# A graph network on one core: the attention logits of the edges move from TensorE to VectorE

## The chip, the core and the metric

The kernel runs on one core of a Trainium2 chip. The metric is the device time of one execution in microseconds (us). Five engines work side by side and meet at semaphores: TensorE (PE in the profile, its weight loads PEld), VectorE (DVE), ScalarE (ACT), GpSimd (POOL) and SyncE (SP), which here only issues transfers. Each engine takes its instructions in the order in which the program writes them.

## The reference

There are 50000 nodes with 128 features, and 50000 edges sorted by their target node. Two graph layers follow each other. The first is an attention layer with 4 heads of 32 features each, and it is the one that the change touches:

```python
xl = (x @ Wl).reshape(n, H, C)
xr = (x @ Wr).reshape(n, H, C)
m = xl[src] + xr[dst]
e = jax.nn.leaky_relu(m, NEG_SLOPE)          # 0.2
logits = jnp.einsum('ehc,hc->eh', e, att)
amax = jax.ops.segment_max(logits, dst, num_segments=n)
ex = jnp.exp(logits - amax[dst])
denom = jax.ops.segment_sum(ex, dst, num_segments=n)
out = jax.ops.segment_sum(alpha[:, :, None] * xl[src], dst, num_segments=n)
```

`src` and `dst` hold the edges and also one loop from each node to itself; `alpha` is `ex / denom[dst]`. A norm over all nodes, an ELU, a residual and a layer norm follow. The second layer is a relational one (4 basis matrices, two rounds), again with a residual and a layer norm.

## The kernel before

The program is a row of stages, and all engines meet at the end of each. The change touches stage 1 alone, and a wait of TensorE ahead of it.

Stage 1 cuts the edges into 4 chains (`CHAINS`) of 100 rows (`ROWS`) with 125 edges each. In row `i` one tile of each chain is worked on, so a row is 4 tiles of up to 126 slots. At the same time the nodes themselves go by in 98 quads (`QUADS`) of 4 tiles, for the loops from a node to itself. What a row is made of:

- POOL issues 8 gathers (L748), 4 of `x[src]` and 4 of `x[dst]`, one for each chain, into buffers that three rows share. It waits for TensorE only to hand back a buffer (`tx_ps`).
- TensorE turns the gathered rows (`turn_edges`, L857 and L859), multiplies them with `Wl` and `Wr` (`project_edges`, L869 to L872), makes the logits (`logits`, L898 and L899), sums per target node (`compact`, L919), turns the maxima back (`turn_back`, L905 and L906), and does the quad of nodes in between (`turn_own` L879, `project_own` L888 and L889).
- ScalarE copies what TensorE leaves in PSUM into SBUF. For the edges it writes `xl[src] + xr[dst]` twice: once as `Relu` with scale 0.8 (L1148), once as a copy with scale 0.2 (L1149). Their sum is the leaky ReLU.
- The logits of the edges are 8 matmuls in a row: for each chain, `att_heads` (a 128x16 matrix that holds `att` in 4 columns of that chain) times each of the two ScalarE results, all added up in one bank, `logit_t`, 16 x 128. They come out with the edges along the free axis, as the maxima want them.
- VectorE makes the slot matrix (L1572), the running maxima (`maxima`, L1586 to L1593), the logits of the nodes' own loops (`attend`: L1562 leaky ReLU, L1564 times `att`, L1566 sum), the weighted rows (`values`, L1602 to L1613) and, every fourth row, the one-hot edge types (L1622).

Several small operands of VectorE in this stage lie in PSUM: `att_ps`, `lane_ps` and `rel_ps` are copies made once, `logit_t`, `gain` and `gain_top` are written there by TensorE or ScalarE. In the profile such an operand is called `bank`, one in SBUF has its own name or `work`. The slot matrix of the two relational rounds (L1868) is the same instruction as L1572, but reads `lane` from SBUF.

On each engine the order of a row is written out in a loop over `i`. TensorE's reads: `turn_edges(i + 1)`, `logits(i - 1)`, `project_edges(i)`, `turn_own(i)`, `compact(i - 2)`, `turn_back(i - 1)`, `project_own(i - 1)`, `weigh(i)`. VectorE's: `slot_matrix(i - 1)`, `maxima(i - 1)`, `attend` of the nodes, `values(i - 1)`, `hot_types(i)`.

Ahead of stage 1, VectorE puts the edge indices into `slots`, TensorE turns them (L835), ScalarE copies them out (L1129), and then the first gather can go. The constant weights come in by 11 transfers that SyncE issues (`weights_in`); TensorE waits for them behind its index transposes.

Of the kernel before, what the change touches and what calls it, by code (L numbers as in the profile page):

```python
# [7 lines left out]
ALU = mybir.AluOpType  # L8
# [3 lines left out]
P = 128  # L12
# [139 lines left out]
def gnn_kernel(nc, x, src, dst, etype, Wl, Wr, att, bias_conv, gn_weight, gn_bias, gn_mean_scale,  # L152
               basis, comp, loop_w, bias, out):
    ctx = ExitStack()
    with ctx:
# [49 lines left out]
        drop_t = sb("drop_t", [CHAINS * H, 3, P])  # L205
        run_max = sb("run_max", [CHAINS * H, P])
        seg_max = sb("seg_max", [CHAINS * H, 2, P])
        exp_arg = sb("exp_arg", [CHAINS * H, 2, P])
        att_c = sb("att_c", [D, 1])
        att_heads = sb("att_heads", [D, CHAINS, CHAINS * H])  # L210
# [51 lines left out]
        def tiles_of(k, tiles=NT, width=D):  # L262
# [25 lines left out]
        tx_ps, xs_cp, xd_cp, pj_ps, l_cp, m_cp = (  # L288
            sem("tx_ps"), sem("xs_cp"), sem("xd_cp"), sem("pj_ps"), sem("l_cp"), sem("m_cp"))
        lg_ps, arg_ok, tb_ps, ex_ok, v_ok, es_ok, ec_ps, ec_cp = (  # L290
            sem("lg_ps"), sem("arg_ok"), sem("tb_ps"), sem("ex_ok"), sem("v_ok"), sem("es_ok"),
            sem("ec_ps"), sem("ec_cp"))
        heads_ok = sem("heads_ok")
# [78 lines left out]

        att_ps, lane_ps, rel_ps = psum[7][:, 0:D], psum[7][:, D:D + P], psum[7][:, D + P:D + P + RELS]
        logit_t = psum[4][0:CHAINS * H, 0:P]
        gain, gain_top = psum[5][:, 384:384 + CHAINS * H], psum[5][:, 448:448 + CHAINS * H]
# [99 lines left out]
        def _(sp):  # L475
# [18 lines left out]
            sp.dma_start(att_c[:, :], att.rearrange("h (c o) -> (h c) o", o=1), allow_slow_non_contiguous=True).then_inc(weights_in, 16)  # L494
# [333 lines left out]
        def _(pe):  # L828
            pe.wait_ge(consts, 12)

            A, B, LEFT, BOTH, SMALL, HOT = (psum[k] for k in (0, 1, 2, 3, 4, 6))
# [13 lines left out]
            pe.wait_ge(weights_in, 16 * 11)  # L845
# [62 lines left out]
            def compact(i):  # L908
# [4 lines left out]
                if (i + 2) % 4 == 2:  # L913
                    pe.wait_ge(hot_cp, (i + 2) // 4 + 1)
                if (i + 2) % 4 == 3 and i + 2 < ROWS:
                    pe.wait_ge(coef_cp, (i + 2) // 4 + 1)
# [6 lines left out]
            def weigh(i):  # L923
                n = i // 4
                if i % 4 in (1, 2) and i >= 2:
                    pe.wait_ge(ec_cp, i - 1)
# [15 lines left out]
            for i in range(ROWS + 2):  # L942
                if i + 1 < ROWS:
                    turn_edges(i + 1)
                if 1 <= i <= ROWS:
                    logits(i - 1)
# [176 lines left out]
        def _(act):  # L1123
            st = Steps(act, act_steps)

            A, B, LEFT, BOTH, SMALL, HOT = (psum[k] for k in (0, 1, 2, 3, 4, 6))
# [14 lines left out]
            def edges_projected(i):  # L1141
# [4 lines left out]
                if i >= 2:  # L1146
                    act.wait_ge(lg_ps, i - 1)
                act.activation(flat(8, i % 2), BOTH[:, :], ACT.Relu, scale=1.0 - SLOPE)  # L1148
                act.activation(flat(14, i % 2), BOTH[:, :], ACT.Copy, scale=SLOPE).then_inc(m_cp, 1)  # L1149
# [14 lines left out]

            def gains(i):
                act.wait_ge(tb_ps, i + 1)
                if i:
                    act.wait_ge(v_ok, i)
                n = CHAINS * H
                act.activation(gain_top, SMALL[:, P + n:P + 2 * n], ACT.Copy)  # L1170
                act.activation(gain, SMALL[:, P:P + n], ACT.Exp).then_inc(ex_ok, 1)  # L1171
# [24 lines left out]
            for i in range(ROWS + 2):  # L1196
                if i + 1 < ROWS:
                    edges_turned(i + 1)
                if i < ROWS:
# [194 lines left out]
        def _(dve):  # L1394
# [72 lines left out]
            dve.wait_ge(weights_in, 16 * 11)  # L1467
# [84 lines left out]
            st.did(dve.memset(att_heads[:, :, :], 0.0))  # L1552
            st.wait()
            for c in range(CHAINS):
                for h in range(H):
                    rows = slice(h * C, (h + 1) * C)
                    last = dve.tensor_copy(att_heads[rows, c, c * H + h:c * H + h + 1], att_c[rows, :])
            last.then_inc(heads_ok, 1)

            def attend(m, m_quad, to, ok):  # L1560
# [3 lines left out]
                st.did(dve.tensor_tensor(m_quad, m_quad, over_tiles(att_ps, P, 4), ALU.mult))  # L1564
# [429 lines left out]
```

## Time and profile before

| What | Value |
|---|---|
| Three executions | 3520.67, 3525.09 and 3525.70 us; median 3525.09 us |
| The profiled execution | 3525.09 us, span from first to last instruction 3523.2 us |
| Gathers of stage 1 (L748) | 800, from 18.25 us to 1044.66 us of the span |
| Busy over the span | PE 87%, DVE 68%, POOL 61%, ACT 52% |
| Granted TensorE clock | 0.958 of full over the span, 0.98 in stage 1 |

A row of a timeline reads: start in us from the start of the span, us that it took, engine, line, operation, output<-inputs, shape, count, and in brackets how long the engine was idle before it and what ended that. "issue" means that the engine waited for nothing that the profile shows. Each float32 matmul of the program shows as two MATMUL records.

### The profile page before, as it was taken

The numbers are of one execution on the slowest core, as the hardware profiler recorded it, in microseconds if no ns is written. First come the engines' busy times: TensorE is split into PE (matmuls) and PEld (weight loads), VectorE is DVE, ScalarE is ACT, GpSimd is POOL, SyncE is SP. The second block draws the span as 40 slices with busy tenths as digits, with TensorE's granted clock in tenths as the row PEclk, the third lists the DMA queues.
The fourth block names the chain that finished last, engine by engine and source line by source line (L and its number), as shares of the span: only waits on it lengthen the run. The fifth ranks groups of instructions, "written<-read, shape, count | busy, mean of one in ns | idle before, by whom it ended". The sixth has DMA issues, their size and how long they took to land. (4 is left out here: it accounts for less than half of the span.)

```text
span 3523.2 us, 65964 instructions
## 1 busy us (share of the span) xinstructions
PE 3061.5 (87%) x17551; PEld 2170.5 (62%) x17551; DVE 2378.3 (68%) x7747; ACT 1846.4 (52%) x4346; POOL 2158.5 (61%) x2605
## 2 busy tenths in 40 slices
PE   4999999999994888788779999969979999967775
PEld 3887777777773555577645555558845555545554
DVE  3665556555554999777767777734447777758887
ACT  2554455444442444599846666524436666635554
POOL 6777777777760222388867777612257777726666
PEclk9999999999996999899989999989989999989998
DMA  4555555555543888588623333369933333359896
GB/s 93 135 139 130 126 135 135 130 132 132 128 121 103 242 247 243 192 269 270 228 78 104 104 103 105 97 216 297 293 120 104 104 104 104 104 156 290 279 284 199
DMA packets 647765, 579.29 MB, mean 164 GB/s; under 512 B 74467, under 2 KB 534628, under 8 KB 647396
## 3 DMA queue, kind: packets, MB, share of 16 engines
q1 hardware_dynamic: 494580, 335.02, 32.5%
q0 software_dynamic: 82688, 207.65, 21.1%
q10 hardware_dynamic: 70128, 32.39, 3.4%
q8 instruction: 147, 2.41, 0.3%
q14 instruction: 222, 1.82, 0.2%
HBM read 366.34 MB, written 208.43 MB: 163 GB/s over the span
## 5 line engine op out<-in xcount | busy, mean ns | idle before, releaser
L1879 DVE SCALAR_TENSOR_TENSOR work<-bank,coef,work 128x128 f32<-128x128 f32 x2400 | 674.9, 344 | 239.9 <-ACT work L1314 235.4
L1045 PE MATMUL bank<-basis_s,work 128*128 128x512 f32 x1600 | 755.8, 595 | 1.5 <-ACT work L1307 1.5
L748 POOL DMA_INDIRECT work<-in_x_dram,slot_src x400 | 390.7, 977 | 130.0 <-issue 129.4
L748 POOL DMA_INDIRECT work<-in_x_dram,slot_dst x400 | 392.2, 980 | 121.9 <-issue 121.9
L797 POOL DMA_INDIRECT work<-x_d,slot_src x400 | 382.1, 955 | 131.8 <-issue 121.6
L797 POOL DMA_INDIRECT work<-h_d,slot_src x400 | 382.0, 955 | 132.0 <-issue 121.6
L1314 ACT ACTIVATE work<-bank,coef 128x128 f32<-128x128 f32 x800 | 293.9, 367 | 226.3 <-PE bank L1045 226.3
L1045 PEld LDWEIGHTS bank<-basis_s,work 128*128 128x128 f32 x1600 | 274.5, 191 | 196.7 <-issue 192.8
L1091 PE MATMUL bank<-work,loop_s 128*128 128x512 f32 x392 | 214.9, 631 | 72.7 <-ACT work L1355 72.7
L762 POOL DMA_DIRECT2D conv_d<-work x99 | 73.8, 750 | 324.8 <-DVE work L1768 315.5
L1056 PEld LDWEIGHTS bank<-work 128*126 128x126 f32 x1600 | 207.7, 189 | 101.6 <-issue 100.9
L1097 PEld LDWEIGHTS bank<-work 128*128 128x128 f32 x1552 | 208.6, 195 | 95.9 <-issue 95.9
L1145 ACT ACTIVATE work<-bank 128x512 f32<-128x512 f32 x100 | 59.7, 597 | 369.8 <-PE bank L872 365.8
L1036 PEld LDWEIGHTS bank<-ident,work 128*128 128x128 f32 x800 | 84.9, 142 | 223.1 <-DMA work<-x_d,slot_src 90.2
L1602 DVE TENSOR_TENSOR work<-work,bank 128x512 f32<-128x512 f32 x100 | 68.8, 688 | 225.1 <-ACT bank L1171 141.8
L1355 ACT ACTIVATE work<-bank 128x512 f32<-128x512 f32 x196 | 114.8, 585 | 196.6 <-issue 115.3
L1056 PE MATMUL bank<-work 128*126 128x128 f32 x1600 | 209.7, 274 | 5.5 <-ACT work L1320 3.2
L816 POOL DMA_DIRECT2D h_d<-work x99 | 53.7, 543 | 256.1 <-DVE work L1911 256.0
L1097 PE MATMUL bank<-work 128*128 128x128 f32 x1552 | 208.9, 279 | 0.0
L1017 PE MATMUL bank<-work,ident 128*128 128x128 f32 (+1 forms) x782 | 162.0, 289 | 44.9 <-DVE work L1829 44.6
L1036 PE MATMUL bank<-ident,work 128*128 128x128 f32 x800 | 132.4, 288 | 60.6 <-DMA work<-x_d,slot_src 29.2
L982 PE MATMUL bank<-work,ones 128*128 128x512 f32 x392 | 179.7, 603 | 3.5 <-ACT work L1239 3.5
(279 smaller groups left out, 7458.3 us busy)
## 6 DMA issues: line engine op xcount, KB each, us to landing
w_d<-work SPq DMA_DIRECT2D x800, 62.5 KB
work<-in_x_dram SPq DMA_DIRECT2D x194, 256.0 KB, 3.1
work<-x_d SPq DMA_DIRECT2D x194, 256.0 KB, 3.9
w_d<-work SPq DMA_DIRECT2D x400, 66.9 KB
work<-w_d SPq DMA_DIRECT2D x398, 64.0 KB, 3.2
work<-w_d ACTq DMA_DIRECT2D x390, 64.0 KB, 3.3
xl_d<-work SPq DMA_DIRECT2D x97, 256.0 KB
work<-xl_d SPq DMA_DIRECT2D x97, 256.0 KB, 3.7
```

The lines of the kernel that those rows point to most:

```text
L748: pool.indirect_dma_start(quad(k, i % 3)[:, c, :], None, x, bass.IndirectOffsetOnAxis(ap=table[:, a:a + 1], axis=0)).then_inc(e_in[i % 3], 16)
L797: pool.indirect_dma_start(quad(0, i % 3)[:, c, :], None, (x1_d, h1_d)[l], bass.IndirectOffsetOnAxis(ap=slot_src[:, a:a + 1], axis=0)).then ...
L982: last = pe.matmul(psum[b][:, 0:whole * D], ones[:, :], rows[:, 0:whole, :].rearrange("p t d -> p (t d)"), start=False, stop=False, skip_g ...
L1017: pe.matmul(to[0:rows, at], ident[0:rows, 0:rows], skip_rows(q)[0:rows, t, :], start=True, stop=False)
L1036: last = pe.transpose(psum[0][:, c * P:(c + 1) * P], quad(0, i % 3)[:, c, :], ident[:, :])
L1045: pe.matmul(psum[YBANKS[k % 5]][:, :], quad(1, i % 2)[:, c, :], basis_s[:, l, :, :].rearrange("k b n -> k (b n)"), start=True, stop=True). ...
L1056: last = pe.matmul(psum[5 + c // per_bank][0:SLOTS, o:o + width], quad(4, i % 3, SLOTS)[:, c, :], quad(2, i % 3, width)[:, c, :], start=Tr ...
L1091: pe.matmul(to[:, 0:m], loop_s[:, l, :], work[7][:, (q % 2) * 512:(q % 2) * 512 + m], start=True, stop=False, skip_group_check=True)
L1097: last = pe.matmul(at, packed(q, D)[:, t, :], sel.rearrange("r (t p) -> r t p", t=4), start=False, stop=t == n - 1, skip_group_check=True)
L1314: act.activation(quad(2, i % 3, width)[:, c, 0:D], psum[YBANKS[k % 5]][:, 0:D], ACT.Copy, scale=coef[:, i, l, c, 0:1]).then_inc(r["first"], 1)
L1355: act.activation(work[7][:, (q % 2) * 512:(q % 2) * 512 + m], psum[q % 2][:, 0:m], ACT.Copy).then_inc(r["nt_cp"], 1)
L1879: ins = dve.scalar_tensor_tensor(o, psum[YBANKS[k % 5]][:, b * D:(b + 1) * D], coef[:, i, l, c, b:b + 1], o, ALU.mult, ALU.add)
```

## The change

The logits of the edges are no longer made by TensorE. ScalarE copies `xl[src] + xr[dst]` out of PSUM once, without a slope, and VectorE runs `attend` on it, as it does for the nodes: leaky ReLU, times `att`, sum over each head. The result, `logit`, has the edges on the partitions, so TensorE turns it (`turn_logits`, one transpose) and ScalarE copies it out (`logits_turned`) before `maxima` can use it. Three things go with it. All the small operands of VectorE that lay in PSUM now lie in SBUF (`att_b`, `lane`, `rel_id`, `logit_t`, `gain`, `gain_top`, the last three in two buffers). The sum `xl[src] + xr[dst]` is built by 8 matmuls of 128 columns, where it was 2 of 512. The transfer of `att_c` is gone, so `weights_in` counts to 10 transfers, and TensorE waits for them ahead of its first index transposes. The one-hot bank moves from 6 to 7, and the waits that shared bank 6 go.

```diff
-            sp.dma_start(att_c[:, :], att.rearrange("h (c o) -> (h c) o", o=1), allow_slow_non_contiguous=True).then_inc(weights_in, 16)
...
             pe.wait_ge(consts, 12)
+            pe.wait_ge(weights_in, 16 * 10)
 
-            A, B, LEFT, BOTH, SMALL, HOT = (psum[k] for k in (0, 1, 2, 3, 4, 6))
+            A, B, LEFT, BOTH, SMALL, HOT = (psum[k] for k in (0, 1, 2, 3, 4, 7))
...
-            pe.wait_ge(weights_in, 16 * 11)
...
-                both = slice(i % 2 * 512, (i % 2 + 1) * 512)
-                pe.matmul(BOTH[:, :], w_lr[:, 0:D], work[5][:, both], start=True, stop=False)
-                pe.matmul(BOTH[:, :], w_lr[:, D:2 * D], work[6][:, both], start=False, stop=True)
                 for c in range(CHAINS):
-                    last = pe.matmul(LEFT[:, c * P:(c + 1) * P], quad(5, i % 2)[:, c, :], w_lr[:, 0:D], start=True, stop=True)
+                    at = slice(c * P, (c + 1) * P)
+                    xs, xd = quad(5, i % 2)[:, c, :], quad(6, i % 2)[:, c, :]
+                    pe.matmul(LEFT[:, at], xs, w_lr[:, 0:D], start=True, stop=True)
+                    pe.matmul(BOTH[:, at], xs, w_lr[:, 0:D], start=True, stop=False)
+                    last = pe.matmul(BOTH[:, at], xd, w_lr[:, D:2 * D], start=False, stop=True)
...
-            def logits(i):
-                pe.wait_ge(m_cp, i + 1)
-                pe.wait_ge(heads_ok, 1)
+            def turn_logits(i):
+                pe.wait_ge(lg_ok, i + 1)
                 if i:
                     pe.wait_ge(ex_ok, i)
-                for c in range(CHAINS):
-                    pe.matmul(logit_t, att_heads[:, c, :], quad(8, i % 2)[:, c, :], start=c == 0, stop=False)
-                    last = pe.matmul(logit_t, att_heads[:, c, :], quad(14, i % 2)[:, c, :], start=False, stop=c == CHAINS - 1)
-                last.then_inc(lg_ps, 1)
+                pe.transpose(SMALL[0:CHAINS * H, 0:P], logit[:, i % 2, :], ident[:, :]).then_inc(tg_ps, 1)
...
-                act.activation(flat(8, i % 2), BOTH[:, :], ACT.Relu, scale=1.0 - SLOPE)
-                act.activation(flat(14, i % 2), BOTH[:, :], ACT.Copy, scale=SLOPE).then_inc(m_cp, 1)
+                act.activation(flat(8, i % 2), BOTH[:, :], ACT.Copy).then_inc(m_cp, 1)
...
+            def logits_turned(i):
+                act.wait_ge(tg_ps, i + 1)
+                if i >= 2:
+                    act.wait_ge(arg_ok, i - 1)
+                act.activation(logit_t[:, i % 2, :], SMALL[0:CHAINS * H, 0:P], ACT.Copy).then_inc(tg_cp, 1)
...
-            st.did(dve.tensor_copy(att_ps, att_b[:, :]))
-            st.did(dve.tensor_copy(lane_ps, lane[:, :]))
-            st.did(dve.tensor_copy(rel_ps, rel_id[:, :]))
...
-                st.did(dve.tensor_tensor(m_quad, m_quad, over_tiles(att_ps, P, 4), ALU.mult))
+                st.did(dve.tensor_tensor(m_quad, m_quad, over_tiles(att_b[:, :], P, 4), ALU.mult))
...
-                dve.tensor_tensor(pick[:, :, 1:SLOTS], lane_ps[:, 1:SLOTS].unsqueeze(1).to_broadcast([P, CHAINS, TE]),
+                dve.tensor_tensor(pick[:, :, 1:SLOTS], lane[:, 1:SLOTS].unsqueeze(1).to_broadcast([P, CHAINS, TE]),
...
+                if i < ROWS:
+                    dve.wait_ge(m_cp, i + 1)
+                    if i >= 2:
+                        dve.wait_ge(tg_ps, i - 1)
+                    attend(flat(8, i % 2), quad(8, i % 2), logit[:, i % 2, :].rearrange("p (t h) -> p t h", h=H), lg_ok)
```

VectorE in the middle of stage 1, one row of edges, before (line, operation, output<-inputs, shape of the output; `bank` is PSUM):

```order
L1593 TENSOR_TENSOR exp_arg<-bank,seg_max 16x126
L1562 SCALAR_TENSOR_TENSOR work<-work 128x512
L1564 TENSOR_TENSOR work<-work,bank 128x512
L1566 TENSOR_REDUCE self_logit<-work 128x16
L1602 TENSOR_TENSOR work<-work,bank 128x4x128
L1603 COPY work<-bank 128x4x4
L1604 TENSOR_TENSOR work<-bank,slot_last 128x4x4
L1607 COPY work<-slot_node 128x4
L1612 TENSOR_TENSOR work<-work,bank 1x4x128
L1613 TENSOR_TENSOR work<-work,bank 1x4x4
L1572 TENSOR_TENSOR work<-bank,slot_row 128x4x125
```

The same place after, with the new line numbers (L1545, L1547 and L1549 are the lines of `attend`, L1585 to L1596 those of `values`, L1555 that of the slot matrix):

```order
L1576 TENSOR_TENSOR exp_arg<-logit_t,seg_max 16x126
L1545 SCALAR_TENSOR_TENSOR work<-work 128x512
L1547 TENSOR_TENSOR work<-work,att_b 128x512
L1549 TENSOR_REDUCE self_logit<-work 128x16
L1545 SCALAR_TENSOR_TENSOR work<-work 128x512
L1547 TENSOR_TENSOR work<-work,att_b 128x512
L1549 TENSOR_REDUCE logit<-work 128x16
L1585 TENSOR_TENSOR work<-work,gain 128x4x128
L1586 COPY work<-gain 128x4x4
L1587 TENSOR_TENSOR work<-gain_top,slot_last 128x4x4
L1590 COPY work<-slot_node 128x4
L1595 TENSOR_TENSOR work<-work,gain 1x4x128
```

A second `attend` stands between that of the nodes and `values`, and no instruction of the row reads a bank any more.

TensorE in a row of edges before, from the second half of `turn_edges` to the projection of the left side (a matmul of the program is one row here):

```order
L859 MATMUL bank<-ident,work 128x128 x4
L898 MATMUL bank<-work,att_heads 16x128
L899 MATMUL bank<-work,att_heads 16x128
L898 MATMUL bank<-work,att_heads 16x128
L899 MATMUL bank<-work,att_heads 16x128
L898 MATMUL bank<-work,att_heads 16x128
L899 MATMUL bank<-work,att_heads 16x128
L898 MATMUL bank<-work,att_heads 16x128
L899 MATMUL bank<-work,att_heads 16x128
L869 MATMUL bank<-work,w_lr 128x512
L870 MATMUL bank<-work,w_lr 128x512
L872 MATMUL bank<-w_lr,work 128x128 x4
```

The same place after, where L867 to L869 are the three matmuls of one chain:

```order
L855 MATMUL bank<-ident,work 128x128 x4
L893 MATMUL bank<-ident,logit 16x128
L867 MATMUL bank<-w_lr,work 128x128
L868 MATMUL bank<-w_lr,work 128x128
L869 MATMUL bank<-w_lr,work 128x128
L867 MATMUL bank<-w_lr,work 128x128
L868 MATMUL bank<-w_lr,work 128x128
L869 MATMUL bank<-w_lr,work 128x128
```

One transpose stands for 8 matmuls, and two more such groups of three follow.

TensorE at the head of the program before, with the semaphores that each row waits for:

```order
L835 MATMUL bank<-ident,slots 128x100 [waits idx_ok,consts]
L835 MATMUL bank<-ident,slots 128x100 x7
L838 MATMUL bank<-chain_f,before_row 100x4 [waits row_ok]
L839 MATMUL bank<-chain_f,ones 128x4
L843 MATMUL bank<-ident,slots 128x100 [waits slot_ok]
L843 MATMUL bank<-ident,slots 128x100 x19
L857 MATMUL bank<-ident,work 128x128 [waits comp_in,slot_cp,e_in0,pos_ok,weights_in]
```

And after:

```order
L832 MATMUL bank<-ident,slots 128x100 [waits idx_ok,weights_in,consts]
L832 MATMUL bank<-ident,slots 128x100 x7
L835 MATMUL bank<-chain_f,before_row 100x4 [waits row_ok]
L836 MATMUL bank<-chain_f,ones 128x4
L840 MATMUL bank<-ident,slots 128x100 [waits slot_ok]
L840 MATMUL bank<-ident,slots 128x100 x19
L853 MATMUL bank<-ident,work 128x128 [waits comp_in,e_in0,slot_cp,pos_ok]
```

The wait for the weights has moved from the first `turn_edges` to the transposes that the first gather depends on.

## Rows read from the trace of the kernel before

**Rows 1.** Lines view, gathers of stage 1: count | busy us, mean ns | idle before.

```profile
L748 POOL DMA_INDIRECT work<-in_x_dram,slot_dst x400 | 392.2, 980 | 121.9 <-issue 121.9
L748 POOL DMA_INDIRECT work<-in_x_dram,slot_src x400 | 390.7, 977 | 130.0 <-issue 129.4 <-PE bank L859 0.6
```

**Rows 2.** View of the one line L748 (durations in ns: least/median/most).

```profile
L748 POOL DMA_INDIRECT work<-in_x_dram,slot_dst x400: 940/944/1604, 19.8 to 1043.7; - x134
```

**Rows 3.** Windows view of the middle of stage 1: each engine's busy us.

```profile
core 0: us, PE busy (x) PEld busy (x) DVE busy (x) ACT busy (x) POOL busy (x), PEclk, DMA share, GB/s
200.00:1000.00 800.00, 759.43 (x5401) 616.25 (x5400) 468.39 (x1336) 395.68 (x977) 609.82 (x625) 0.98 0.53 131
```

**Rows 4.** Timelines of stage 1: gathers beside VectorE, the long ones and ordinary ones.

```profile
106.75 1.50 POOL L748 DMA_INDIRECT work<-in_x_dram,slot_dst  x1 [0.30 <-issue]
106.77 0.67 DVE L1562 SCALAR_TENSOR_TENSOR work<-work 128x512 f32<-128x512 f32 x1
...
212.99 0.67 DVE L1562 SCALAR_TENSOR_TENSOR work<-work 128x512 f32<-128x512 f32 x1
213.24 1.24 POOL L748 DMA_INDIRECT work<-in_x_dram,slot_src  x1 [0.30 <-issue]
...
497.26 0.67 DVE L1562 SCALAR_TENSOR_TENSOR work<-work 128x512 f32<-128x512 f32 x1
497.82 0.95 POOL L748 DMA_INDIRECT work<-in_x_dram,slot_src  x1 [0.30 <-issue]
...
501.56 0.94 POOL L748 DMA_INDIRECT work<-in_x_dram,slot_dst  x1 [0.30 <-issue]
501.59 0.69 DVE L1602 TENSOR_TENSOR work<-work,bank 128x512 f32<-128x512 f32 x1 [2.22 <-ACT bank L1171]
```

**Rows 5.** Timeline of the first relational round, where the slot matrix reads SBUF twice.

```profile
1785.23 0.67 DVE L1868 TENSOR_TENSOR work<-lane,slot_row 128x500 f32<-128x500 f32 x1
1785.29 1.43 POOL L797 DMA_INDIRECT work<-x_d,slot_src  x1 [0.30 <-issue]
```

**Rows 6.** View of the one line L1562, durations in ns.

```profile
L1562 DVE SCALAR_TENSOR_TENSOR work<-work x98: 668/669/671, 78.0 to 1061.1; 128x512 f32<-128x512 f32 x98
```

**Rows 7.** Lines view of VectorE, 200 to 1000 us.

```profile
L1564 DVE TENSOR_TENSOR work<-work,bank 128x512 f32<-128x512 f32 x78 | 53.7, 688 | 2.7
L1566 DVE TENSOR_REDUCE self_logit<-work 128x16 f32<-128x512 f32 x78 | 53.5, 686 | 2.7
```

**Rows 8.** Timeline of stage 1: logits and projection on TensorE.

```profile
500.49 0.46 PE L888 MATMUL bank<-w_lr,work 128*128 128x128 f32 x2 [0.16 <-ACT work L1149]
...
503.31 0.39 PE L898 MATMUL bank<-work,att_heads 128*16 128x128 f32 x2
505.16 1.12 PE L869 MATMUL bank<-work,w_lr 128*128 128x512 f32 x2
507.88 0.60 PE L879 MATMUL bank<-ident,work 128*128 128x128 f32 x4
...
509.80 0.46 PE L888 MATMUL bank<-w_lr,work 128*128 128x128 f32 x2 [0.16 <-ACT work L1149]
511.65 0.60 PE L932 MATMUL bank<-ident,work 128*128 128x128 f32 x4
```

**Rows 9.** Windows around a wait of TensorE for data, columns as in Rows 3.

```profile
512.20:514.70 2.50, 0.05 (x1) 0.00 (x0) 1.19 (x4) 1.23 (x3) 1.89 (x3) 1.00 0.60 116
514.99:518.41 3.42, 3.42 (x18) 2.49 (x17) 0.00 (x0) 1.09 (x2) 2.50 (x4) 0.50 0.21 55
```

**Rows 10.** Timeline of the head of the program.

```profile
13.02 1.57 PE L835 MATMUL bank<-ident,slots 100*128 100x100 f32 x8 [13.02 <-DVEq L1466]
14.62 0.50 ACT L1129 ACTIVATE slot_dst<-bank 128x400 int32<-128x400 f32 x1 [0.16 <-PE bank L835]
17.63 0.42 DVE L1474 CAST tile_f<-raw 100x500 f32<-100x500 int32 x1 [4.81 <-DMA loop_s<-in_L_gnn_loop_w_dram]
18.25 1.29 POOL L748 DMA_INDIRECT work<-in_x_dram,slot_src  x1 [8.40 <-issue]
```

More of the change, by code:

```diff
@@ L205, in gnn_kernel @@
         drop_t = sb("drop_t", [CHAINS * H, 3, P])
+        logit = sb("logit", [P, 2, CHAINS * H])
+        logit_t = sb("logit_t", [CHAINS * H, 2, P])
         run_max = sb("run_max", [CHAINS * H, P])
@@ L208, in gnn_kernel @@
         exp_arg = sb("exp_arg", [CHAINS * H, 2, P])
-        att_c = sb("att_c", [D, 1])
-        att_heads = sb("att_heads", [D, CHAINS, CHAINS * H])
+        gain = sb("gain", [P, 2, CHAINS * H])
+        gain_top = sb("gain_top", [P, 2, CHAINS * H])
         join = sb("join", [1, 8, H])
@@ L287, in gnn_kernel @@
             [sem(f"ew_out{c}") for c in range(CHAINS)])
[L288 to L291, printed above, removed]
+        tx_ps, xs_cp, xd_cp, pj_ps, l_cp, m_cp, lg_ok = (
+            sem("tx_ps"), sem("xs_cp"), sem("xd_cp"), sem("pj_ps"), sem("l_cp"), sem("m_cp"), sem("lg_ok"))
+        tg_ps, tg_cp, arg_ok, tb_ps, ex_ok, v_ok, es_ok, ec_ps, ec_cp = (
+            sem("tg_ps"), sem("tg_cp"), sem("arg_ok"), sem("tb_ps"), sem("ex_ok"), sem("v_ok"), sem("es_ok"),
             sem("ec_ps"), sem("ec_cp"))
-        heads_ok = sem("heads_ok")
         qt_ps, qt_cp, qp_ps, ql_cp, qm_cp, ql_ok = (
@@ L912, in compact @@
                     pe.wait_ge(ec_cp, i)
[L913 to L916, printed above, removed]
                 for c in range(CHAINS):
@@ L945, in _ @@
                 if 1 <= i <= ROWS:
-                    logits(i - 1)
+                    turn_logits(i - 1)
                 if i < ROWS:
@@ L1124, in _ @@
             st = Steps(act, act_steps)
-            A, B, LEFT, BOTH, SMALL, HOT = (psum[k] for k in (0, 1, 2, 3, 4, 6))
+            A, B, LEFT, BOTH, SMALL, HOT = (psum[k] for k in (0, 1, 2, 3, 4, 7))
             for k in range(7):
@@ L1146, in edges_projected @@
                 if i >= 2:
-                    act.wait_ge(lg_ps, i - 1)
-                act.activation(flat(8, i % 2), BOTH[:, :], ACT.Relu, scale=1.0 - SLOPE)
-                act.activation(flat(14, i % 2), BOTH[:, :], ACT.Copy, scale=SLOPE).then_inc(m_cp, 1)
+                    act.wait_ge(lg_ok, i - 1)
+                act.activation(flat(8, i % 2), BOTH[:, :], ACT.Copy).then_inc(m_cp, 1)
             def own_turned(q):
@@ L1163, in own_projected @@
                 act.activation(flat(12, q % 2), BOTH[:, :], ACT.Copy).then_inc(qm_cp, 1)
+            def logits_turned(i):
[3 more added lines that the diff above has]
+                act.activation(logit_t[:, i % 2, :], SMALL[0:CHAINS * H, 0:P], ACT.Copy).then_inc(tg_cp, 1)
             def gains(i):
                 act.wait_ge(tb_ps, i + 1)
-                if i:
-                    act.wait_ge(v_ok, i)
+                if i >= 2:
+                    act.wait_ge(v_ok, i - 1)
                 n = CHAINS * H
-                act.activation(gain_top, SMALL[:, P + n:P + 2 * n], ACT.Copy)
-                act.activation(gain, SMALL[:, P:P + n], ACT.Exp).then_inc(ex_ok, 1)
+                act.activation(gain_top[:, i % 2, :], SMALL[:, P + n:P + 2 * n], ACT.Copy)
+                act.activation(gain[:, i % 2, :], SMALL[:, P:P + n], ACT.Exp).then_inc(ex_ok, 1)
             def compacted(i):
@@ L1198, in _ @@
                     edges_turned(i + 1)
+                if 1 <= i <= ROWS:
+                    logits_turned(i - 1)
                 if i < ROWS:
@@ L1547, in by_head @@
                 return a.rearrange("p t (h c) -> p t h c", h=H)
-            st.did(dve.tensor_copy(att_ps, att_b[:, :]))
-            st.did(dve.tensor_copy(lane_ps, lane[:, :]))
-            st.did(dve.tensor_copy(rel_ps, rel_id[:, :]))
[L1552 to L1558, printed above, removed]
             def attend(m, m_quad, to, ok):
@@ L1578, in maxima @@
                 k = i % 2
-                lg, arg, seg, gap = logit_t, exp_arg[:, k, :], seg_max[:, k, :], drop_t[:, i % 3, :]
+                lg, arg, seg, gap = logit_t[:, k, :], exp_arg[:, k, :], seg_max[:, k, :], drop_t[:, i % 3, :]
                 carried = seg_max[:, 1 - k, TE:TE + 1]
-                dve.wait_ge(lg_ps, i + 1)
+                dve.wait_ge(tg_cp, i + 1)
                 dve.wait_ge(drop_in[i % 3], 16 * (i // 3 + 1))
```

14 lines of the change are left out of this document (5 added, 9 removed).

## The prediction

> **What bounds the kernel now.** The change lies in stage 1, so I read the page for that stage's engines, then the windows view, then the lines of each engine, then timelines of single rows. In the windows view TensorE looks like the bound: 759 of 800 us busy [rows 3]. It isn't. POOL issues 800 gathers between 18.25 and 1044.66 us, busy 392.2 + 390.7 = 782.9 us, and all its idle time is "issue", 251.9 us, of which 8.4 stand before the first gather [rows 1, 10]; the other 243.5 us are 0.305 us between any two. 782.9 + 243.5 = 1026.4 us is the whole stretch. POOL never waits for TensorE in it but for 0.6 us. So a row of edges lasts as long as its 8 gathers, 10.26 us, and whoever wants to move stage 1 must move the gathers.
>
> **What makes a gather long.** The median gather takes 0.944 us, the longest 1.604 [rows 2], and the means are 0.977 and 0.980 [rows 1]. 800 x 0.944 = 755.2, so 27.7 us are on top. The timelines show where they come from [rows 4]. A gather that starts 0.02 us before L1562 takes 1.50 us, one that starts 0.25 us after it takes 1.24, one that starts 0.56 us after it takes 0.95. In each case the gather goes on 0.55 us after the start of L1562, as if it had stood still until then. L1562 reads `work` from SBUF for both of its inputs. A gather that starts 0.03 us before L1602, which is as long but reads a bank and `work`, takes 0.94. The slot matrix of the relational round reads SBUF twice and a gather beside it takes 1.43 [rows 5]. So, by these rows: a gather is held by a VectorE instruction with two SBUF inputs, and not by one that reads PSUM for one of them. VectorE isn't held in turn: L1562 takes 668 to 671 ns in all 98 cases [rows 6].
>
> The longest hold is 1.604 - 0.944 = 0.66 us, so an instruction of 512 elements catches every gather whose start falls into a window of 0.66 us, and holds it for 0.33 us on average. With 8 gathers in a row of T us, starting at any phase, one such instruction costs 8 x 0.66 x 0.33 / T = 1.74 / T us a row. For before that is 0.17 us x 98 = 17 us, and about 1 us more for the scan L1590, a quarter as wide. The trace has 27.7. So the two meet 1.5 times as often as by chance.
>
> **The change, part by part.**
>
> *The operands that leave PSUM, and the second `attend`.* After it, seven instructions of a row with some 500 elements have both inputs in SBUF, where it was one: leaky ReLU and product of `attend`, twice (4), the product in `values` (L1602), the same for the carried row (L1612), the slot matrix (L1572). Short ones join: the two scans and the subtraction of `maxima` (126 elements), a one-hot instruction each row on average, two products of 16 columns; together I put them at half a wide one, 0.9 / T. Sum 7 x 1.74 + 0.9 = 13.1 / T. A gather that isn't held takes 0.944 + 0.305 = 1.249 us, eight of them 9.99. The row follows from T = 9.99 + 13.1 / T: T = 11.16 us, 1.17 us a row held, 117 us for the stage. Against 27.7 before: **+89 us**.
>
> Bounds. If only the new leaky ReLU holds and products don't, it is 1.74 / 10.3 x 100 = +17 us. If the seven meet the gathers 1.5 times as often as by chance, as the one does now, 19.7 / T gives T = 11.7 and +141. If a gather can't slip in between a leaky ReLU and its product, which follow each other at once, each pair is one window of 0.66 + 0.70 = 1.36 us and costs 8 x 1.36 x 0.68 = 7.4 / T; then 2 x 7.4 + 3 x 1.74 + 0.9 = 20.9 / T, T = 11.76 and +149. If whole runs of VectorE act as one window, T passes 13 us and the loss 300. I take +89: seven windows spread over the row even out what one window's fixed place does, and nothing in the rows shows a gather held for more than one instruction.
>
> The Trainium skill, "SBUF — State Buffer", section "Who interferes with whom", has a sentence that speaks against this price: a `tensor_tensor` is said not to stall DMA issue, since it takes only the read side of the shared pair and descriptor generation needs the write side (marked there as inferred). By it the products would cost nothing. The same section says that a VectorE instruction with two SBUF inputs contends with a GpSimd instruction that reads SBUF. L1868 is such a product and its gather took 1.43 us [rows 5], so the trace goes with the second sentence.
>
> *VectorE's work.* It is busy 468.4 of 800 us, 6.0 us a row [rows 3]. The second `attend` adds 0.67 + 0.69 + 0.69 [rows 6, 7] and two gaps, 2.1 us: 8.1 us a row, below the 9.99 of unheld gathers. The gathers hide it. If they didn't, it would cost nothing still, until something else adds 3 us. Behind the new wait for `m_cp` stand `values` and the next slot matrix, and TensorE's `compact` waits for `values`, two rows later.
>
> *TensorE.* It loses 8 matmuls, 503.31 to 505.16, 1.85 us, and gets one transpose, some 0.2. The projection takes 505.16 to 507.88, 2.72 us now; as 12 matmuls of 128 columns, at the pace of `project_own` (8 in 1.85 us, 509.80 to 511.65), 2.8 us [rows 8]. From 9.3 us a row at full clock (509.80 less 500.49, the same place a row earlier) it falls to 7.7. Nothing waits for that, so it saves 0. ScalarE gets a short copy for a long one.
>
> *The path of one row.* Turned edges 0.9, transpose 0.35, projection 2.9, ScalarE 1.1, `attend` 2.1, `values` 1.9, slot matrix 0.8: 10 us if nothing overlapped, and still under 11.16.
>
> *The head.* TensorE's index transposes started at 13.02; now they wait for the last weights, which land at 17.63 (VectorE stands before L1474 for them). The copies of ScalarE and the first gather hang on it, so the gathers start up to 4.6 us later, less some 0.2 for the one transfer gone. The first gather came 3.1 us after ScalarE's second copy ended at 15.12 [rows 10]; if that gap belongs to POOL and not to the copy, it hides most, and 1.5 remains. I take **+4.4**. The 20 small VectorE instructions that made `att_heads` and the PSUM copies go too, behind gathers: 0.
>
> *The tail.* After the last gather two rows pass through the engines alone, each with `attend`, transpose and copy (2.1 + 0.35 + 0.3) for 8 matmuls and a ScalarE copy (1.85 + 0.5): **+1**.
>
> *Sum.* 89 + 4.4 + 1 = 94 us on the profiled execution's 3525.1 us (span 3523.2 and 1.9 around it), which is the median of the runs too: **3620 us**, +2.7%.
>
> **The rivals.**
>
> *A: the gathers aren't held by the products, and the time stays or falls.* Then POOL goes on as now and only the head moves: 3525 + 4.4 = 3530, +0.1%. Should the one meeting that exists also fall out of step, up to 27.7 us come back: 3502. What decides is whether gathers beside the product with `att_b` stay at 0.944. For it: the page's sentence above. Against it: L1868.
>
> *B: pairs or runs act as one window*: +149 + 5 = 3679, or more, up to 3830. For it: a product follows its leaky ReLU within 0.03 us. Against it: no row.
>
> *C: the engines' own chain becomes the bound.* TensorE idles more, and after 2.5 idle us its granted clock was 0.50 for 3.42 us [rows 9], the lower level, 1.2 GHz. One such stretch a row makes 7.7 + 1.7 = 9.4 us, under 11.16. At half clock for more than 45% of the time it becomes the bound; all the time, 15.4 us a row, 3525 + 514 = about 4040. Half way to that, 13 us a row, 3800. Against it: the mean clock of 0.98 over 800 us [rows 3] is 16 us lost, some 9 such stretches in 78 rows; every row would need more than one.
>
> *D: only leaky ReLUs hold.* 3525 + 17 + 5 = 3547.
>
> **How the numbers follow.** Forecast 70%, A 7% (faster 3, same 4), B 10%, C 8%, D 5%. A measurement of this kernel tells 0.2%, 7 us, from no change. Faster 0.03, same 0.04, slower 0.93. The forecast's own range, from meetings a little under chance to the 1.5 times, is 3590 to 3666; B's first price widens it to 3690, and part of D and of rarer meetings to 3575.
>
> **What would show it.** In the profile after: POOL still without a wait but "issue" in stage 1, median gather 0.944, mean about 1.09, 117 us on top of 755; long ones beside L1545, L1547, L1585, L1595, L1555. The row at 11.2 us. VectorE 8.1 us busy a row, with waits left. TensorE idle for data in most rows, clock well under 0.98 without effect. The first gather at 22.6. The other stages unmoved. It is wrong if L748's successor waits for TensorE (C), or if its mean stays under 1.0 (A, D) or passes 1.2 (B).

## The result, and the profile after

The changed kernel takes 3583.93 us (median of 4 executions, 3573.18 to 3585.95); the kernel before, run beside it, 3524.40 us. The ratio is 1.0165, with a 95% interval of 1.0142 to 1.0186. By the ratio the kernel became slower by 58 us (59.5 us lie between the medians); the prediction said 95 us slower, 3620 us, with a range of 3575 to 3690 us.

The profiled execution took 3583.6 us. The gathers of stage 1, now line L744, in the lines view (count | busy us, mean ns | idle before), and in the view of the one line (least/median/most, ns). They answer to [rows 1, 2]:

```profile
L744 POOL DMA_INDIRECT work<-in_x_dram,slot_src x400 | 423.4, 1059 | 130.9 <-issue 121.6 <-ACT slot_dst L1116 9.2
L744 POOL DMA_INDIRECT work<-in_x_dram,slot_dst x400 | 417.8, 1045 | 122.0 <-issue 122.0
...
L744 POOL DMA_INDIRECT work<-in_x_dram,slot_src x400: 941/947/1642, 18.9 to 1101.3; - x134
L744 POOL DMA_INDIRECT work<-in_x_dram,slot_dst x400: 941/947/1653, 20.5 to 1102.5; - x134
```

The idle time between the gathers is the same as before, 0.305 us each, and POOL waits for no engine once it has begun. The busy time went from 782.9 to 841.2 us: 58.3 us, and 58.5 us lie between the two profiled executions (3525.1 and 3583.6): it is the whole loss. The median is 0.947, 3 ns more than before; the mean rose to 1.05. The windows view of the same 800 us as [rows 3]:

```profile
core 0: us, PE busy (x) PEld busy (x) DVE busy (x) ACT busy (x) POOL busy (x), PEclk, DMA share, GB/s
200.00:1000.00 800.00, 639.50 (x4870) 612.31 (x4869) 581.63 (x1473) 350.95 (x923) 620.10 (x591) 0.90 0.50 124
```

TensorE, which had looked like the bound with 759 us, is down to 640, its clock to 0.90, and VectorE is up from 468 to 582 us. Neither shows in the time. A timeline of one row of edges in the changed kernel, POOL and VectorE only (L1585 and L1595 are `values`, L1555 the slot matrix, L1569 to L1576 `maxima`, L1545 to L1549 `attend`), shows what does:

```profile
600.68 0.95 POOL L744 DMA_INDIRECT work<-in_x_dram,slot_src  x1 [0.30 <-issue]
600.92 0.68 DVE L1585 TENSOR_TENSOR work<-work,gain 128x512 f32<-128x512 f32 x1
...
601.88 0.68 DVE L1595 TENSOR_TENSOR work<-work,gain 1x512 f32<-1x512 f32 x1
601.94 1.45 POOL L744 DMA_INDIRECT work<-in_x_dram,slot_dst  x1 [0.30 <-issue]
602.49 0.15 DVE L1596 TENSOR_TENSOR work<-work,gain 1x16 f32<-1x16 f32 x1
602.79 0.68 DVE L1555 TENSOR_TENSOR work<-lane,slot_row 128x500 f32<-128x500 f32 x1
603.39 0.17 DVE L1557 COPY work<-slot_open 128x4 f32<-128x4 f32 x1
603.69 0.94 POOL L744 DMA_INDIRECT work<-in_x_dram,slot_src  x1 [0.31 <-issue]
...
606.33 0.14 DVE L1569 COPY run_max<-seg_max 16x1 f32<-16x1 f32 x1 [2.78 <-ACT logit_t L1155]
...
607.39 0.28 DVE L1576 TENSOR_TENSOR exp_arg<-logit_t,seg_max 16x126 f32<-16x126 f32 x1
607.44 1.65 POOL L744 DMA_INDIRECT work<-in_x_dram,slot_dst  x1 [0.30 <-issue]
607.60 0.67 DVE L1545 SCALAR_TENSOR_TENSOR work<-work 128x512 f32<-128x512 f32 x1
608.31 0.69 DVE L1547 TENSOR_TENSOR work<-work,att_b 128x512 f32<-128x512 f32 x1
609.04 0.69 DVE L1549 TENSOR_REDUCE self_logit<-work 128x16 f32<-128x512 f32 x1
609.40 0.95 POOL L744 DMA_INDIRECT work<-in_x_dram,slot_src  x1 [0.30 <-issue]
```

The gather at 601.94 starts 0.06 us after L1595 and takes 1.45 us, 0.51 too long; that at 607.44, 0.16 us ahead of L1545, takes 1.65, 0.71 too long. In the kernel before, the same `values` instructions read `gain` from a bank and held nothing. There 160 gathers start from 0.05 to 0.5 us after the start of one of the wide instructions that read a bank (L1564, L1572, L1602, L1612), and none of them is longer than the median by over 6 ns. One of them, from that kernel's timeline:

```profile
502.56 0.68 DVE L1612 TENSOR_TENSOR work<-work,bank 1x512 f32<-1x512 f32 x1
...
502.81 0.95 POOL L748 DMA_INDIRECT work<-in_x_dram,slot_src  x1 [0.30 <-issue]
```

The timeline of the changed kernel shows a second thing: a gather that has been let go comes back 1.25 us after that moment. After L1595 it comes back at 603.69, when the slot matrix (602.79) has read its operands. After L1545 it comes back at 609.40, when the product L1547 (608.31) has. One hold carries the next gather past the next instruction that could hold it.

### The profile page after: what moved, and what is told of

Its sections match the earlier page's. It is cut to its first block and busy times, and to the rows that moved or that the text cites. A ratio compares the mean times of both kernels' runs of the same rounds, so it can differ in the third digit from the quotient of the medians.

```text
span 3581.8 us, 65764 instructions
## 1 busy us (share of the span) xinstructions
PE 2957.1 (83%) x17251; PEld 2212.4 (62%) x17251; DVE 2565.8 (72%) x8027; ACT 1815.4 (51%) x4346; POOL 2222.8 (62%) x2605
## 5 line engine op out<-in xcount | busy, mean ns | idle before, releaser
L744 POOL DMA_INDIRECT work<-in_x_dram,slot_src x400 | 423.4, 1059 | 130.9 <-issue 121.6
L744 POOL DMA_INDIRECT work<-in_x_dram,slot_dst x400 | 417.8, 1045 | 122.0 <-issue 122.0
L853 PE MATMUL bank<-ident,work 128*128 128x128 f32 x400 | 80.5, 336 | 223.1 <-DMA work<-in_x_dram,slot_dst 221.7
L1023 PEld LDWEIGHTS bank<-ident,work 128*128 128x128 f32 x800 | 84.9, 142 | 227.7 <-DMA work<-x_d,slot_src 91.6
L853 PEld LDWEIGHTS bank<-ident,work 128*128 128x128 f32 x400 | 53.6, 168 | 236.4 <-DMA work<-in_x_dram,slot_dst 232.7
L1023 PE MATMUL bank<-ident,work 128*128 128x128 f32 x800 | 132.1, 288 | 65.0 <-DMA work<-x_d,slot_src 29.6
```

Source lines behind the costliest of these rows:

```text
L744: pool.indirect_dma_start(quad(k, i % 3)[:, c, :], None, x, bass.IndirectOffsetOnAxis(ap=table[:, a:a + 1], axis=0)).then_inc(e_in[i % 3], 16)
L853: pe.transpose(A[:, c * P:(c + 1) * P], quad(0, i % 3)[:, c, :], ident[:, :])
L1023: last = pe.transpose(psum[0][:, c * P:(c + 1) * P], quad(0, i % 3)[:, c, :], ident[:, :])
```

## The experiments

Two theories stood against each other. H: the stage is 999 us plus the holds, and the holds come from VectorE instructions with two SBUF inputs. R: the second `attend`, its 2 us of VectorE a row and the waits around it, costs the time. "Holds" below are the busy time of the 800 gathers less 800 x 0.944 = 755.2 us: 27.7 us in the kernel before, 86.0 in the changed one. Each kernel was timed beside the kernel before (medians 3519 to 3521 us), and each change of the time is given by its ratio.

**The operands alone.** The kernel before, with three of the PSUM copies read from SBUF.

```diff
-        att_ps, lane_ps, rel_ps = psum[7][:, 0:D], psum[7][:, D:D + P], psum[7][:, D + P:D + P + RELS]
+        att_ps, lane_ps, rel_ps = att_b[:, :], lane[:, :], rel_id[:, :]
```

> The kernel before, but the product with att, the slot matrix and the one-hot types read att_b, lane and rel_id from SBUF; the logits stay on TensorE, gain and logit_t in PSUM. Theory H (a gather stands still until a VectorE instruction with two SBUF inputs has read them, and the stage is 999 us plus these holds): three wide instructions a row can hold gathers instead of one; at random phase T = 9.99 + 5.6/T = 10.5 us a row, 53 us held, +25 us, about 3550 us, and gathers held beside the product and the slot matrix. Theory R (the second attend on VectorE, its 2 us a row and the wait of TensorE for it, costs the time; where operands lie does not matter): 3525 us, holds at 28 us.

Measured: ratio 1.0051 (1.0033 to 1.0068), +18 us, holds 49.8 us (in the rows below, 405.2 + 399.8 - 755.2). H said 53 us of holds and +25 us, which is just above the interval (+12 to +24 us). R, which said no change, is outside it. In this trace 26 gathers are held beside the product with `att_b` and 10 beside the slot matrix, 14.5 us together; the leaky ReLU, untouched by the edit, holds 32.4 us, where it held 24.0.

**The logits alone.** The kernel before, with `attend` for the edges on VectorE and one transpose, every small operand left in PSUM. This kernel left the projection as it was, with the features on the partitions, so its logits are not those of the reference; each instruction has the size and the waits that it should.

```diff
-                for c in range(CHAINS):
-                    pe.matmul(logit_t, att_heads[:, c, :], quad(8, i % 2)[:, c, :], start=c == 0, stop=False)
-                    last = pe.matmul(logit_t, att_heads[:, c, :], quad(14, i % 2)[:, c, :], start=False, stop=c == CHAINS - 1)
-                last.then_inc(lg_ps, 1)
+                pe.transpose(logit_t, logit[:, i % 2, :], ident[:, :]).then_inc(lg_ps, 1)
...
+                    attend(flat(8, i % 2), quad(8, i % 2), logit[:, i % 2, :].rearrange("p (t h) -> p t h", h=H), lg_ok)
```

> The kernel before, but with the logits of the edges made by VectorE as in the changed kernel (one ScalarE copy, attend, one transpose on TensorE); att, lane, rel_id, gain and the turned logits stay in PSUM. Theory H: two wide instructions a row can hold gathers (the leaky ReLUs); T = 9.99 + 3.8/T = 10.36, 37 us held, +10 us, 3535 us. Theory R: the whole of the loss, about 3584 us.

Measured: ratio 1.0005 (0.9995 to 1.0015), +2 us; holds 42.8 us. R's 59 us are out. H's +10 us is outside the interval too (-2 to +5 us), though its 37 us of holds are not far off.

**The same with the right projection**, the change's 12 matmuls of 128 columns added. It computes all that the reference asks for.

> As e2_logits_only, with the projection in 12 matmuls of 128 columns as in the changed kernel, so that the edges lie on the partitions as attend needs them: the whole algorithm of the change, with every small operand still in PSUM. H: two wide instructions hold (the two leaky ReLUs), about 40 us, +10 to +15 us over the kernel before. R: +59 us.

Measured: ratio 1.0012 (0.9995 to 1.0028), +4 us; holds 32.6 us. H's +10 to +15 us lie at the upper end of the interval (-2 to +10 us) and above it. So the change without the move of its small operands, and without the new wait at the head, costs 4 us of 58, and the measurement can't tell that from nothing.

**Gain alone.** The kernel before with `gain` and `gain_top` in SBUF.

```diff
-        gain, gain_top = psum[5][:, 384:384 + CHAINS * H], psum[5][:, 448:448 + CHAINS * H]
+        gain, gain_top = stat[:, 0, 0:CHAINS * H], stat[:, 1, 0:CHAINS * H]
```

> The kernel before with gain and gain_top in SBUF and nothing else: the product in values and its carried row read SBUF twice. H: three wide instructions a row can hold, by random phase 53 us held, +25 us; the changed kernel's own record, where the product held only 0.07 us at a time and the carried row up to 0.5, says 21 us of its 86 lie on these two, so +20 us, 3540 us. R: no change, 3520 us.

Measured: ratio 1.0059 (1.0040 to 1.0077), +21 us; holds 55.9 us. H said 53 us of holds and +20 to +25 us, R no change.

**A pause**, to move the instructions of VectorE against the gathers without adding two-input work.

```diff
+                dve.memset(work[15][:, 0:384], 0.0)
                 if 2 <= i <= QUADS + 1:
```

> The changed kernel with one memset of 384 columns (0.4 us, no SBUF input) on VectorE in each row, ahead of the attend of the nodes. H with random phase: holds stay at 86 us, time at 3584 us within 10. H with locked phase (the place of each instruction against the gathers is the same in every row): holds move by more than 15 us, up or down, and the time with them, with nothing else changed. R: each row 0.4 us longer, 3624 us.

Measured: ratio 1.0181 (1.0164 to 1.0198), +64 us; holds 96.6 us. The holds moved by 10.6 us: they did not stay at 86, as random phase would have it, and did not move by the 15 us that locked phase asked for, so this run doesn't decide between the two. It isn't R's 3624 us, which would be a ratio of 1.028. It isn't a clean pause either: in 36 places the leaky ReLU behind the memset held a gather for longer than anything in the changed kernel did, up to 1.06 us, see the end.

**Another order, the same work.** The changed kernel with the slot matrix behind `maxima`.

```diff
-                    slot_matrix(i - 1)
                     maxima(i - 1)
+                    slot_matrix(i - 1)
```

> The changed kernel with the slot matrix of VectorE moved behind maxima: the same instructions, the same work, another place in the row. Holds were 86 us. H at random phase: 86 us again within 5, time as the changed kernel's within 7 us. H at locked phase: the holds differ by more than 10 us, up or down, and the time moves with them. R (VectorE's work and waits cost the time): no change, as neither is on TensorE's path here.

Measured: ratio 1.0241 (1.0209 to 1.0272), +85 us, where the changed kernel has +58; holds 108.3 us against 86.0. Locked phase asked for a difference of over 10 us, random phase for less than 5, R for no change. Nothing was added, so the place of an instruction decides what it holds. But this is not phase alone: the longest hold is new too, and 50 of the gathers are held for longer than any in the changed kernel, 51.9 us in all. In the timeline of this kernel:

```profile
298.58 0.28 DVE L1576 TENSOR_TENSOR exp_arg<-logit_t,seg_max 16x126 f32<-16x126 f32 x1
298.65 2.29 POOL L744 DMA_INDIRECT work<-in_x_dram,slot_dst  x1 [0.30 <-issue]
298.78 0.66 DVE L1555 TENSOR_TENSOR work<-lane,slot_row 128x500 f32<-128x500 f32 x1
299.37 0.15 DVE L1557 COPY work<-slot_open 128x4 f32<-128x4 f32 x1
299.44 0.67 DVE L1545 SCALAR_TENSOR_TENSOR work<-work 128x512 f32<-128x512 f32 x1
300.15 0.69 DVE L1547 TENSOR_TENSOR work<-work,att_b 128x512 f32<-128x512 f32 x1
```

The gather takes 2.29 us, 1.35 too long: it goes on 0.55 us after the start of L1545, not after that of L1555. Each instruction from the subtraction L1576 to L1545 starts before the one ahead of it has ended (L1545 at 299.44, L1557's end at 299.52): the waits that the program has between them were already met, and the four held as one. Behind L1545, VectorE waits for that instruction's own result, from 300.11 to 300.15, and the hold doesn't reach across that: the gather went on at 299.99, 0.55 us after L1545's start.

**The last wide hold of the kernel before taken away.** The leaky ReLU of the nodes reads one input from the projection's bank.

```diff
+                    dve.scalar_tensor_tensor(flat(12, q % 2), psum[3][:, :], SLOPE, flat(12, q % 2), ALU.mult, ALU.max).then_inc(qr_ok, 1)
```

It stands between `slot_matrix` and `maxima`, and TensorE waits for `qr_ok` where it waited for `qm_cp`.

> The kernel before, but the leaky ReLU of the nodes takes one of its two inputs from the PSUM bank of the projection instead of the SBUF copy, and stands ahead of maxima; TensorE waits for it before it writes that bank again. H: the last wide instruction that held gathers is gone, holds fall from 28 to under 6 us, time 3525 - 24 = 3501 us. R: the work of VectorE is the same and TensorE has one more wait, 3525 us or a little more.

Measured: ratio 0.9926 (0.9910 to 0.9943), 26 us faster than before; holds 5.7 us. H said 24 us and under 6 us of holds; R said nothing would be gained.

**More of the same.** The running maximum in PSUM, and `lane` of both relational rounds in a bank that is free there.

```diff
+        run_max = psum[4][0:CHAINS * H, 256:256 + P]
...
+                lane_bank = psum[6][:, 0:P]
+                st.did(dve.tensor_copy(lane_bank, lane[:, :]))
```

> As e5_own_from_psum, with the running maximum of maxima in PSUM and the slot matrix of both relational rounds reading lane from a PSUM bank. H: holds of the attention stage from 5.7 to about 1 us, and of the 800 gathers of the relational rounds, 764 us busy against 755 unheld, some 9 us: 13 us below e5, about 3480 us. R: as e5.

Measured: ratio 0.9901 (0.9877 to 0.9926), 3486.5 us, 35 us faster than the kernel before: the fastest kernel of this study. Holds of stage 1 are 3.0 us, those of the first gathers beside VectorE's work at the head; H had said about 1, and 3480 us. The busy time of the relational gathers went from 764.1 us in the kernel before to 757.0.

**The change without any hold.** The right-projection kernel, with both leaky ReLUs reading the bank and the two edits of the kernel just told.

```diff
+                    pe.wait_ge(er_ok, i)
...
+                    dve.scalar_tensor_tensor(flat(8, i % 2), psum[3][:, :], SLOPE, flat(8, i % 2), ALU.mult, ALU.max).then_inc(er_ok, 1)
```

> The algorithm of the changed kernel (logits of the edges on VectorE, 12 small matmuls, a transpose) with every wide VectorE instruction reading at most one input from SBUF: both leaky ReLUs take one input from the projection's PSUM bank, the small operands lie in PSUM, as do the running maximum and the lane table of the relational rounds. H: no holds, so as fast as e10_best, 3486 us, within 10, though VectorE works 2 us more in each row. R: VectorE's work and the two new waits of TensorE on it cost 10 to 60 us over e10_best.

Measured: ratio 1.0426 (1.0408 to 1.0443), 3668 us. H's number failed here by 180 us, and R's, 10 to 60 us over the fastest kernel, too. In its waits view (who waited for whom: us, times, longest), between 200 and 1000 us:

```profile
PE bank L873 <- DVE work L1623: 188.2, 68, 3.9
POOL work L748 <- PE bank L859: 146.4, 66, 4.9
```

The holds are gone: the 800 gathers take 0.944 us in the mean. But TensorE now waits in every row for VectorE to read the bank, 2.8 us each, and POOL waits for TensorE to hand back a buffer. By these waits the engines' own chain is the bound, at 11.6 us a row (gathers from 17.8 to 1182.0 us): a hold traded for a longer wait. Which of the new waits is to blame is read from the view; no run takes one away alone. It does not speak against H for the changed kernel, where POOL has no such wait. It says that H's "999 us plus holds" is a floor which holds only while the chain stays below it.

**The head.** The changed kernel with the wait for the weights where it was.

```diff
-            pe.wait_ge(weights_in, 16 * 10)
...
+            pe.wait_ge(weights_in, 16 * 10)
             pe.wait_ge(pos_ok, 1)
```

> The changed kernel with TensorE's wait for the weights back behind the index transposes. If the wait costs what the prediction put on it, the first gather starts 4.4 us sooner than at 18.86. If POOL can't start before about 18.2 us in any case (in the kernel before it stood idle for 3.1 us after its last visible input), it starts at about 18.2 and the time changes by 0.6 us, which no round can tell.

Measured: the transposes begin at 12.97 us, the first gather at 17.50, against 16.45 and 18.86 in the changed kernel. So the wait costs 1.4 us of the 3.5 by which it delays the transposes; neither of the two expected starts, 14.5 and 18.2 us, was met. The ratio, 1.0168 (1.0147 to 1.0188), can't tell it. Timelines of the head, first of the changed kernel:

```profile
16.45 1.57 PE L832 MATMUL bank<-ident,slots 100*128 100x100 f32 x8 [16.45 <-DMA loop_s<-in_L_gnn_loop_w_dram]
18.05 0.51 ACT L1116 ACTIVATE slot_dst<-bank 128x400 int32<-128x400 f32 x1 [0.16 <-PE bank L832]
18.86 1.30 POOL L744 DMA_INDIRECT work<-in_x_dram,slot_src  x1 [9.20 <-ACT slot_dst L1116]
```

And of the kernel with the wait put back:

```profile
12.97 1.57 PE L831 MATMUL bank<-ident,slots 100*128 100x100 f32 x8 [12.97 <-DVEq L1460]
14.57 0.50 ACT L1116 ACTIVATE slot_dst<-bank 128x400 int32<-128x400 f32 x1 [0.16 <-PE bank L831]
17.50 1.29 POOL L744 DMA_INDIRECT work<-in_x_dram,slot_src  x1 [7.71 <-issue]
```

The gathers of four kernels, for the sums above; in this order: operands alone, gain alone, the right projection, and the fastest kernel.

```profile
L748 POOL DMA_INDIRECT work<-in_x_dram,slot_src x400 | 405.2, 1013 | 129.4 <-issue 129.4
L748 POOL DMA_INDIRECT work<-in_x_dram,slot_dst x400 | 399.8, 1000 | 121.9 <-issue 121.9
```

```profile
L748 POOL DMA_INDIRECT work<-in_x_dram,slot_dst x400 | 410.5, 1026 | 122.0 <-issue 122.0
L748 POOL DMA_INDIRECT work<-in_x_dram,slot_src x400 | 400.6, 1002 | 129.7 <-issue 129.4 <-PE bank L859 0.3
```

```profile
L748 POOL DMA_INDIRECT work<-in_x_dram,slot_src x400 | 394.7, 987 | 129.4 <-issue 129.4
L748 POOL DMA_INDIRECT work<-in_x_dram,slot_dst x400 | 393.1, 983 | 121.9 <-issue 121.9
```

```profile
L748 POOL DMA_INDIRECT work<-in_x_dram,slot_src x400 | 379.5, 949 | 129.8 <-issue 129.2 <-PE bank L859 0.6
L748 POOL DMA_INDIRECT work<-in_x_dram,slot_dst x400 | 378.7, 947 | 122.0 <-issue 122.0
...
L797 POOL DMA_INDIRECT work<-x_d,slot_src x400 | 378.5, 946 | 131.9 <-issue 121.7 <-POOLq L354 10.2
L797 POOL DMA_INDIRECT work<-h_d,slot_src x400 | 378.5, 946 | 132.0 <-issue 121.7 <-POOLq L354 10.3
```

All kernels side by side, as differences from the kernel before (holds 27.7 us; for those whose gathers are not shown, the holds come from the same lines of their traces):

| Kernel | Holds, us | Holds against before | Time against before |
|---|---|---|---|
| fastest kernel | 3.0 | -25 | -35 |
| own leaky ReLU from the bank | 5.7 | -22 | -26 |
| logits on VectorE, right projection | 32.6 | +5 | +4 |
| logits on VectorE alone | 42.8 | +15 | +2 |
| operands alone | 49.8 | +22 | +18 |
| gain alone | 55.9 | +28 | +21 |
| changed, wait for the weights put back | 83.0 | +55 | +59 |
| the changed kernel | 86.0 | +58 | +58 |
| changed, with the pause | 96.6 | +69 | +64 |
| changed, slot matrix behind | 108.3 | +81 | +85 |
| the change without any hold | 0.0 | -28 | +150 |

Over a spread of 120 us the time follows the holds, but for the last kernel, where POOL waits. Within the profiled executions the rule is close: from the first gather's start to the last one's end it is 1026.4 us before, 1084.9 in the changed kernel, 1002.0 in the fastest, 1107.4 with the slot matrix behind, each within 0.4 us of 999 plus its holds. What comes behind the last gather varies more than most of these differences, from 2468 to 2480 us in all kernels but the last. The 10 us that the fastest kernel gains beyond its holds are in part the 7 us of the relational rounds. The kernel with the logits alone is 13 us off; the holds are those of its one profiled execution, 3534.6 us, while its ten executions run from 3515 to 3535.

## Why the prediction was right or wrong

*What bounds the kernel.* Right. POOL's gathers set stage 1, and TensorE's 95% did not: 120 us less work on it in 800 us brought nothing.

*What makes a gather long.* Right, and the part on which all else stood. Beside L1545, L1595 and L1555 a held gather goes on 0.55 us after the start of the instruction, as in [rows 4]. Putting operands into SBUF brought the holds, taking L1562's out ended them, and with them the time moved. One of the prediction's rows was no evidence, though, and its conclusion was right by luck there: the gather at 501.56 starts 0.03 us before L1602, and, as the next paragraph shows, it would not have been held with both inputs in SBUF either. The gather beside L1612 above is the row that tells. The sentence of the Trainium skill's "SBUF — State Buffer", "Who interferes with whom", by which a `tensor_tensor` does not stall DMA issue, is against these runs: in the kernel with the operands alone, 26 gathers are held beside the product with `att_b`, for 11.1 us. The other sentence there, on two SBUF inputs against a GpSimd instruction that reads SBUF, is with them.

*The size of the holds.* This is the step that missed: 117 us in the sum, 86 measured. The term that was mis-sized is the window of 0.66 us that each of the seven wide instructions was given. It was read from L1562, which in all 98 rows follows the subtraction of `maxima` at once. The first leaky ReLU of the changed kernel stands in the same place and has that window: all 19 gathers that start between 0.16 us before and 0.03 us after it are held, by 0.58 to 0.71 us. The other six have a shorter one. Of the 64 gathers that start in the same stretch around L1547, L1555, L1585, L1595 or the second L1545, none is held by more than 5 ns. One of them, from the changed kernel's timeline:

```profile
540.51 0.95 POOL L744 DMA_INDIRECT work<-in_x_dram,slot_dst  x1 [0.31 <-issue]
540.58 0.68 DVE L1555 TENSOR_TENSOR work<-lane,slot_row 128x500 f32<-128x500 f32 x1
```

No hold beside them is longer than 0.52 us. Their window opens about 0.04 us after the start and is 0.51 us wide, so at chance one costs 8 x 0.51 x 0.255 / T = 1.04 / T and not 1.74 / T. With 1.74 + 6 x 1.04 + 0.9 = 8.9 / T the prediction's own sum gives T = 10.81 us and 82 us of holds, an estimate made with the result known, against 86.

That the total fits does not make each meeting chance. In the changed kernel the leaky ReLUs hold 26.4 us, the products with `att_b` 28.1, L1595 17.3, the slot matrix 6.2 and L1585 4.2, where 1.04 / T would give L1595, the slot matrix and L1585 9.6 each. The gathers aren't free of each other: a held one comes back 1.25 us after its release, and in the row shown the slot matrix and L1547 were passed over in that way. That the order decides is shown: the same seven instructions give 86 or 108 us. So the 53 us by chance for 49.8 and 55.9 in the two kernels with three wide instructions were in part luck: in the first, 32.4 us stand beside the leaky ReLU, where the prediction's chance gives 17, and 14.5 beside the other two, where it gives 33; in the second, 25.0 stand beside L1612 and 7.0 beside L1602.

The holds are 31 us of the 37 by which the forecast of 95 us was too high; the head and the tail are the others.

*VectorE, TensorE, the path of a row.* Right in that they cost nothing. VectorE rose from 468 to 582 us in 800. The kernel with the right projection bounds all of it together, the second `attend`, the transpose, the 12 small matmuls and the lower clock, at 4 us (-2 to +10), which is no more than a measurement can tell.

*The head.* Mis-sized: 4.4 us in the sum, 0.6 us between the profiled executions (18.25 to 18.86), 1.4 us against the same kernel without the wait. Both assumptions in it were off. The weights landed earlier this time, at 16.4 instead of 17.6 us, and the 3.1 us between ScalarE's copy and the first gather don't hang on the copy, as the prediction's lower bound had it: with the later copy that gap is 0.3 us. What POOL does in that gap no row shows.

*The tail.* One us was put on it. It was not measured by itself; 58.3 us of holds and 0.6 of head leave nothing for it in the 58.5 us between the two profiled executions: behind the last gather lie 2478.6 us before and 2478.1 after.

*The rivals.* A, no holds by products, is out by the operands-alone kernel; so is D. B, several instructions as one window, is out for a leaky ReLU and its product, with a wait for the result between them. It is true where no such wait stands: for the subtraction and the leaky ReLU behind it, and for the run that the moved slot matrix made. C, the chain as the bound, isn't what the changed kernel does, but the kernel without any hold ran into it.

## What to carry to other kernels

Where gathers issued by GpSimd set the pace, look at their mean against their median, and ask of each VectorE instruction beside them whether both of its inputs lie in SBUF. One of them in PSUM is enough to free the gathers, at no cost if the bank has room and no other engine must wait for it; if one must, the wait can cost more than the hold. An engine that is busy 95% of the time isn't the bound when the engine that feeds it has no wait at all.

## What the runs showed of the hardware that was not expected

A hold can be longer than one instruction gives when the next one starts before it has ended: up to 1.35 us from the subtraction to the leaky ReLU behind the moved slot matrix, and up to 1.06 us in the kernel with the pause, where the longest in the changed kernel is 0.71. It does not reach across VectorE's wait for its own result, 0.03 us of idle time between L1545 and L1547. Nor does starting early always join two: in the changed kernel L1585 starts before the sum L1549 ahead of it has ended, and none of the 4 gathers that start up to 0.16 us ahead of it is held. What decides is open.

VectorE's instructions with two inputs from SBUF got a little longer: L1545 took 680 ns on average in the changed kernel, L1562, the same instruction, 668 to 671 in the one before [rows 6]. It isn't the gathers: L1545 took 678 ns where it held one and 682 where it didn't. The cause is open.
